# Normalising the head outputs in two halves of 256 queries, and a first value product that waits only for the copied half

## The edit

The multiplication of a pair of heads with its reciprocals becomes two instructions of 256 queries each. The first stays where the whole one stood, between the reductions of pairs 0 and 1 of the maxima (third quarter); the second stands between the reduction of pair 2 and the adding of the denominators (fourth quarter), and signals that the pair is done. On TensorE the first value product of a head, which writes the lower 64 partitions of the output bank, waits for ScalarE's copy of them alone; the wait for VectorE's addition, which reads the upper 64, moves to the second product.

```diff
-            def normalise_pair(group, parity, k):
-
-                dve.wait_ge(share_in, group * 32 + 32)
-                dve.wait_ge(o_added, group * GROUP + 2 * k + 2)
-                V.tensor_tensor(osum[:, parity, k, :], share[:, k, :], osum[:, parity, k, :],
-                                ALU.mult).then_inc(normed, 1)
+            def normalise_half(group, parity, k, h):
+
+
+                if h == 0:
+                    dve.wait_ge(share_in, group * 32 + 32)
+                    dve.wait_ge(o_added, group * GROUP + 2 * k + 2)
+                cols = slice(h * (BT // 2), (h + 1) * (BT // 2))
+                last = V.tensor_tensor(osum[:, parity, k, cols], share[:, k, cols], osum[:, parity, k, cols], ALU.mult)
+                if h == 1:
+                    last.then_inc(normed, 1)
...
                 if c >= GROUP and 2 <= i < 2 + PAIRS:
-                    normalise_pair(earlier_group, parity, i - 2)
+                    normalise_half(earlier_group, parity, i - 2, 0)
...
                 if after > 1:
                     pair_max(turn, c + 2, 2)
+                if c >= GROUP and 2 <= i < 2 + PAIRS:
+                    normalise_half(earlier_group, parity, i - 2, 1)
                 if c > 0:
                     add_denominators(turn, c - 1)
...
                 if g == 0 and c > 0:
-                    pe.wait_ge(o_added, turn * HEADS + c)
+                    pe.wait_ge(o_copied, turn * HEADS + c)
                 for t in range(4 * g, 4 * g + 4):
                     a = t % 2
+                    if t == 1 and c > 0:
+                        pe.wait_ge(o_added, turn * HEADS + c)
                     last = mm(ps[DK * a:DK * (a + 1), OB, :], vt[:, t, :], pr[:, t // 2, a, :], start=(t < 2),
```

## What the kernel has to compute

```python
def _L1_attn_ref(x, Wq, bq, Wk, bk, Wv, bv, Wo, bo):
    D_MODEL, H, DK, DV = (128, 16, 64, 64)
    B, S, _ = x.shape
    q = (x @ Wq + bq).reshape(B, S, H, DK)
    k = x @ Wk + bk
    v = x @ Wv + bv
    scores = jnp.einsum('bshd,btd->bhst', q, k) / np.sqrt(DK).astype(x.dtype)
    w = jax.nn.softmax(scores, axis=-1)
    out = jnp.einsum('bhst,btd->bshd', w, v).reshape(B, S, H * DV)
    return out @ Wo + bo

x = x + _L0_attn_ref(_layernorm(x), ...)
x = x + _L0_ffn_ref(_layernorm(x), ...)
x = x + _L1_attn_ref(_layernorm(x), ...)
x = x + _L1_ffn_ref(_layernorm(x), ...)
```

## Baseline

| | us |
|---|---|
| median of 3 runs | 1729.92 |
| lowest and highest run | 1728.95, 1731.65 |
| profiled execution, own time | 1730.32 |
| its span in the profile | 1728.6 |
| PE (TensorE) busy | 1611.9 (93%) |
| POOL (GpSimd) busy | 1336.3 (77%) |
| DVE (VectorE) busy | 1115.3 (65%) |
| ACT (ScalarE) busy | 959.0 (55%) |

### Its profile

How to read it: one execution, slowest core, us unless ns; L and a number is a source line. 1 busy time by engine, 2 the same in 40 slices (tenths; PEclk the granted TensorE clock), 3 DMA queues, 4 the chain that set the end, 5 groups by cost and what they waited for, 6 DMA issues and landing times.

```text
span 1728.6 us, 29035 instructions
## 1 busy us (share of the span) xinstructions
PE 1611.9 (93%) x9952; PEld 697.6 (40%) x9952; DVE 1115.3 (65%) x1600; ACT 959.0 (55%) x1155; POOL 1336.3 (77%) x701
## 2 busy tenths in 40 slices
PE   3899997999799999999999999999999999999988
PEld 2798875666322222232232223222222322223326
DVE  6994556556666667667766676676677567677622
ACT  4000103333477777667666766666676676668752
POOL 5875223211399999999998998998899899899991
PEclk8999997999699999999999999999999999999999
DMA  2101100000110121111112001210211121111100
GB/s 78 37 21 28 39 25 19 28 19 9 22 16 13 14 41 18 17 14 38 13 14 42 13 17 15 41 13 13 37 18 14 13 44 15 15 20 31 16 4 25
DMA packets 60896, 40.16 MB, mean 23 GB/s; under 512 B 28720, under 2 KB 55888, under 8 KB 60752
## 3 DMA queue, kind: packets, MB, share of 16 engines
q1 hardware_dynamic: 60320, 38.10, 12.3%
q10 hardware_dynamic: 432, 0.21, 0.0%
HBM read 25.26 MB, written 4.37 MB: 17 GB/s over the span
## 4 chain that ended last, share of the span: by engine, by line
PE 70%; DVE 15%; issue 8%; DMA 4%; ACT 2%; POOL 1%; DVEq 0%; POOLq 0%; ACTq 0%
PE ps L1354 23%; PE ps L1341 7%; DVE cmax L967 5%; PE ps L1302 5%; PE ps L1316 4%; PE ps L1306 4%; PE ps L1240 3%; PE ps L1327 3%; DMA minus_max<-maxima 2%; PE ps L1194 2%; PE ps L1138 2%; DVE osum L988 2%; PE ps L1388 2%; DMA maxima<-m 2%; PE ps L1374 1%
## 5 line engine op out<-in xcount | busy, mean ns | idle before, releaser
L519 POOL TENSOR_TENSOR acc<-acc,pr 128x1024 f32<-128x1024 f32 x382 | 908.9, 2379 | 64.9 <-ACT pr L643 31.1
L967 DVE TENSOR_REDUCE cmax<-ps 128x1 f32<-128x1024 f32 x512 | 626.2, 1224 | 324.5 <-PE ps L1341 319.6
L643 ACT ACTIVATE pr<-ps 128x1024 f32<-128x1024 f32 x512 | 497.8, 1021 | 273.5 <-PE ps L1306 261.2
L1354 PE MATMUL ps<-pr,vt 128*64 128x512 f32 x2048 | 495.9, 604 | 11.5 <-DVE osum L988 8.5
L653 ACT ACTIVATE ps<-minus_max 128x1024 f32<-128x1024 f16 x256 | 263.2, 1028 | 86.0 <-DMA minus_max<-maxima 79.2
L1341 PE MATMUL ps<-khh,qhh 64*128 64x512 f16 x1024 | 206.1, 398 | 31.8 <-DVE cmax L967 30.1
L1354 PEld LDWEIGHTS ps<-pr,vt 128*64 128x64 f32 x2048 | 129.3, 136 | 262.4 <-issue 225.5
L1302 PE MATMUL ps<-qhh,khl 128*128 128x512 f16 x512 | 198.2, 387 | 5.3 <-issue 5.3
L1306 PE MATMUL ps<-qlm,kh 65*128 65x512 f16 x512 | 196.2, 383 | 0.2 <-DMA qlm<-maxima 0.2
L519 POOL TENSOR_TENSOR acc<-pr 128x1024 f32<-128x1024 f32 x64 | 150.7, 2354 | 9.6 <-ACT pr L643 9.6
L1316 PE MATMUL ps<-qhh,khl 128*128 128x512 f16 x512 | 154.1, 382 | 4.1 <-ACT ps L653 3.9
(11 more groups left out here) (180 smaller groups left out, 1976.8 us busy)
## 6 DMA issues: line engine op xcount, KB each, us to landing
minus_max<-maxima SPq DMA_DIRECT2D x64, 128.0 KB, 4.0
share<-inverses SPq DMA_DIRECT2D x14, 512.0 KB, 5.9
qhh<-qhh SPq DMA_DIRECT2D x64, 64.0 KB, 1.9
qlow<-qlm SPq DMA_DIRECT2D x64, 64.0 KB, 1.9
scratch<-ukk SPq DMA_DIRECT2D x32, 96.0 KB, 1.9
sub<-scratch SPq DMA_DIRECT2D x64, 48.0 KB, 1.8
ew<-in_ew SPq DMA_DIRECT2D x24, 128.0 KB, 2.2
x<-in_x SPq DMA_DIRECT2D x4, 256.0 KB, 5.1
```

The source lines that it names most:

```text
L519: nc.gpsimd.tensor_tensor(acc[:, c % 2, :, :], first, pr[:, j, :, :], ALU.add).then_inc(pool_acc, 1)
L643: nc.scalar.activation(pr[:, j, :, :], ps[:, 2 * (j % 2):2 * (j % 2) + 2, :], ACT.Exp).then_inc(p_ready, 1)
L967: V.tensor_reduce(cmax[:, c % 2, i // 2, i % 2:i % 2 + 1], ps[:, at:at + 2, :].rearrange("p b c -> p (b c)"), AX.X, ALU.max).then_inc(mx_f ...
L1354: last = mm(ps[DK * a:DK * (a + 1), OB, :], vt[:, t, :], pr[:, t // 2, a, :], start=(t < 2), stop=(t >= KT - 2))
```

## A guess before measuring

The prediction took TensorE to bound the attention, waiting also for VectorE where a pair is normalised. It summed +6.6 us (halves) and -5.5 us (earlier value product) to +1 us: 1731 us, between 1715 and 1743.

## On the chip

Change in run time: +0.27%.

Over 20 runs of each, taken side by side, the kernel after the change has a median of 1733.32 us and the one before 1727.70 us: ratio 1.0027, 95% interval 1.0019 to 1.0035. By this ratio it is slower by 0.27% (about 4.7 us; the two medians differ by 5.6 us). One run of the kernel before (1993.62 us) and, in the experiments, one with the halves side by side (8185.79 us) were in a slow state, and the ratios are of the fast runs alone.

A forecast was written before the change was run, and what follows sets the result against it.

The forecast's parts named there:

- each half ends at a GpSimd boundary and does not halve: VectorE's multiplication: GpSimd holds a port for a whole instruction, so a half ends only about 0.3 us earlier.
- the second half costs TensorE about 0.45 us in the fourth quarter: Second half held until about 1008.4, delaying denominators and maximum of pair 3 to about 1009.95; TensorE loses about 0.45 us.
- this is lost once in two heads, with the first half's gain swallowed: Heads with a multiplication: one unbroken GpSimd row, so 14 x 0.47 = +6.6 us, the first half's 0.3 us swallowed.
- the earlier first value product gives 5.5 us: TensorE's first value product: about 0.17 us won in some 35 heads without a multiplication, -5.5 us.
- The other side: VectorE's halves take half the time each, about 22 us of waits goes, near 1703 us; faster by over 0.2%: 0.34.
- The sum: Whole kernel: +6.6 us for the halves and -5.5 us for the earlier value product, together +1 us.

The follow-up runs named there:

- the halves side by side: Kernel after, with the value product waiting as before and the second half directly behind the first in the third quarter: 1815.64 us against 1727.18 us of before, ratio 1.0499.

## Review

### Why the kernel became slower, and what the prediction had right and wrong

**The main cause.** VectorE's multiplication has two inputs in SBUF, and while GpSimd's additions of 2.35 us follow each other (one starts every 2.43 us), each such multiplication waits until one of them ends. The whole one took 0.68 us where it started just ahead of such an end (at 1617.43 us, the end at 1617.45) and up to 2.83 us elsewhere. Cutting it in two made two such waits out of one, and the second lies in the fourth quarter of a head, where it holds up the maximum that TensorE waits for next: it costs TensorE 0.57 us in each head, the first half gives 0.26 to 0.45 us back, and two heads take 38.62 us instead of 38.09. With both halves directly behind one another VectorE needed 4.5 us or more for what had taken 2.3 to 2.7 us, and the kernel became 5.0% slower (4.7 to 5.3%) with the same columns multiplied. With instructions that read the same 256 columns as their one input at the same two places each took 0.41 us and the kernel was 0.9% faster than before (0.75 to 1.05%). With the second half left out it was 0.25% faster (0.12 to 0.37%); with both halves, and nothing else changed, 0.17% slower (0.05 to 0.30%). The Trainium skill, "SBUF — State Buffer", section "Who interferes with whom", says that an instruction of VectorE with two SBUF inputs contends with one of GpSimd that reads SBUF, and that the ports they share are an exclusive lock. The runs agree: 0.41 us with one input and 2.0 to 2.6 us with two, where GpSimd is adding all the time.

**That each half ends at a GpSimd boundary and does not halve: right.** GpSimd's addition that began at 1003.99 us in the trace after,

```profile
1003.99 2.41 POOL L519 TENSOR_TENSOR acc<-acc,pr 128x1024 f32<-128x1024 f32 x1
```

marks the end of the one before it; the second half had been issued at 1002.05 and ended at 1004.19, 0.20 us later. A whole multiplication ended 0.47 us behind such a start (1003.79 against 1003.32). The prediction had 0.35 us behind an end, because it spread GpSimd's six additions evenly, 2.475 us apart; they start 2.43 us apart, and only the one behind the multiplication is longer (2.69 us). The reading stands all the same. The difference of 0.27 us is what 256 columns cost, against the 0.3 us that the prediction estimated.

**That the second half costs TensorE about 0.45 us in the fourth quarter: right in kind, somewhat small.** In the trace after TensorE waits 0.41 or 0.42 us there for the maximum of pair 3, and before it did not wait at all there; from product to product it costs 0.57 us (table below).

**That this is lost once in two heads, with the first half's gain swallowed: near in its sum, by luck, and wrong in how it comes about.** The prediction took GpSimd's row of additions as unbroken over two heads. In the trace after it breaks in each head, by 0.48 us in one and 1.55 us in the other (before, by 0.98 us in one of two). On TensorE, two heads with a multiplication differ in four places, each counted from the start of the last low-part score product to the start of the next maxima product, with its wait (the kernel before, and the halves with the value product's wait left where it was):

| place | before | halves alone |
|---|---|---|
| longer head, quarter 3 | 1.56 us | 1.11 us |
| longer head, quarter 4 | 0.23 us | 0.80 us |
| shorter head, quarter 3 | 1.13 us | 0.87 us |
| shorter head, quarter 4 | 0.22 us | 0.80 us |

That is -0.45 + 0.57 - 0.26 + 0.58 = +0.44 us, and with some hundredths in loading weights behind the new waits the 0.53 us measured. So the first half does give its 256 columns back to TensorE, 0.26 us or more in each head, and the second costs 0.57 us in each. The forecast of 0.47 us for two heads was close because two errors cancelled: the cost falls in both heads and not in one, and the first half's gain reaches TensorE and is not swallowed. With 14 such pairs of heads it would be about 7 us (14 x 0.53). Four of the seven groups in which pairs are multiplied repeat this closely (8 pairs, +4.5 us in the trace after); in the first two and the last group the heads differ from one execution to the next by as much as the effect (four heads from 800 us on took 75.78 us before, 74.87 after, 77.22 with the halves alone), so how much they lose stays open.

**That the earlier first value product gives 5.5 us: wrong, and this is the step that failed.** (Its own factors, 0.17 us in 35 heads, make 6.0 us.) The moved wait alone made the kernel 0.09% faster (0 to 0.18%), at most 3 us. Of the 0.26 us that a quarter with the wait takes longer than one without (2.44 against 2.18 us), 0.10 us was won, not the 0.17 forecast. The first two products go to different halves of the array and run side by side (without a wait between them, a pair takes 0.65 us from the first start to the second end, where a single one takes 0.60 on average), so a first product that starts alone only makes the pair longer: 0.81 us in the trace after. The Trainium skill, "TensorE: Matmul & The Clock Gate", section "Part 3: Packing small matmuls — row/col tiling", says that products on different tiles of the array run concurrently, which agrees.

In heads with a multiplication the 0.10 us is then given back at TensorE's next wait (two heads took 38.09 us with the wait moved and 38.09 us before). In the longer head that is the wait behind the multiplication, 1.26 us instead of 1.16. In the shorter one VectorE's list was already without slack. There VectorE also makes the low parts of the next queries, and it has six instructions from the reduction of pair 5 to that of pair 7, two of them in one line of the timeline. Timeline of DVE, kernel after:

```profile
989.45 1.23 DVE L967 TENSOR_REDUCE cmax<-ps 128x1 f32<-128x1024 f32 x1 [2.04 <-PE ps L1347]
990.71 0.69 DVE L988 TENSOR_TENSOR osum<-ps,osum 64x512 f32<-64x512 f32 x1
991.43 1.22 DVE L967 TENSOR_REDUCE cmax<-ps 128x1 f32<-128x1024 f32 x1
992.69 1.53 DVE L980 SCALAR_TENSOR_TENSOR qlm<-ps,bq,qhh 64x512 f16<-64x512 f32 x2
994.25 1.22 DVE L967 TENSOR_REDUCE cmax<-ps 128x1 f32<-128x1024 f32 x1
```

and of PE:

```profile
995.62 0.41 PE L1347 MATMUL ps<-khh,qhh 64*128 64x512 f16 x2 [0.16 <-DVE cmax L967]
```

From the first of these to TensorE's products is 6.17 us, and it was 6.17 us before (993.71 to 999.88). There the trace records no wait of TensorE, yet its products started 0.14 us behind the end of the last reduction (0.15 us now), so VectorE already set the pace. In heads without a multiplication whatever is won is not seen in the whole: leaving out two heads that differ from one execution to the next by up to 3 us, those heads together took 616.4 and 619.8 us in the two traces with the wait moved, and 616.2 to 620.8 us in the five without.

**The other side, both halves at half the time and 1703 us: refuted.** It needed a length that goes by columns. Even with no hold at all (the one-input instructions, with the value product's wait not moved) the gain was 16.3 us, not the 22 us that this counted for the halves.

**The sum.** Forecast was +1 us, as +6.6 for the halves and -5.5 for the value product; measured is +4.7 us (3.3 to 6.0). The halves by themselves were measured at +2.9 us (0.9 to 5.2) and the value product at -1.6 us (-3.1 to 0), so neither interval reaches its forecast: the value product's gain was put 3.9 us too high and the halves' loss 3.7 us too high. The two misses have opposite signs, and so it is partly luck that the forecast time was near. The two parts measured alone add up to +1.3 us, less than the +4.7 us of the whole change; their intervals are wide enough for both, and what the rest is stays open.

### What to carry to other kernels

Before splitting an instruction to fit a gap beside an engine that never pauses, look at whether its length is its own: if its end follows the other engine's boundaries and a shorter form ends at the same boundary, every piece pays the wait again, and the fewest pieces are the cheapest. A wait moved off the first of two products that run side by side buys little, and a saving of a tenth of a microsecond on TensorE is worth only what the next wait on it leaves over, so read the slack of the next two or three waits before counting it.

### What the runs showed of the hardware that was not expected

- VectorE gets in between two additions of GpSimd that follow each other without a gap, and GpSimd pays for it: the addition behind a whole multiplication was recorded with 2.68 or 2.69 us, behind a half with 2.41 or 2.42 us, and otherwise with 2.35 or 2.36 us.

```profile
1003.32 2.69 POOL L519 TENSOR_TENSOR acc<-acc,pr 128x1024 f32<-128x1024 f32 x1
```

  (Timeline of POOL, kernel before.)
- Two halves directly behind each other don't share one turn: the second waited 2.56 us although it had been ready when the first ended.
- With the two halves directly behind each other, TensorE's granted clock fell from 1.00 to 0.50 (1.2 GHz) during a wait of 2.96 us and stayed there for some 6 us, which is part of the 5% of that kernel; the waits of 0.4 to 1.2 us of the kernels before and after left it at 1.00 (1150 to 1160 and 1170 to 1180 us).
